# A decoder layer: token remainders reordered at a border between stages, and three of twelve block moves on another engine

### Which function is being tuned?

```python
x = x + attn(layernorm(x), ...)                       # convolution, 16 heads of 64
x = x + xattn(layernorm(x), ctx_4096, mask, ...)      # 32 heads of 128, the stage touched here
x = x + ffn(layernorm(x), ...)                        # 8 low-rank experts with a softmax router

# xattn, per head h, batch b of 8, 128 tokens each
h_q = rmsnorm(hidden) @ w_q.T ; h_k = kv @ w_k.T ; h_v = kv @ w_v.T
score = softmax(where(mask, h_q @ h_k.T + position_bias, -inf))
out = hidden + (score @ h_v) @ w_out.T
```

### What was edited?

ScalarE makes nine of the twelve moves in the last group's quarters 57 to 59 and VectorE the other three, behind `turn_blocks` and ahead of its own four blocks. At the border, the third step of T3's first sum goes behind the mask operation of quarter 1, T1's second remainder goes ahead of the first query remainders, T4's second and T3's first remainder go from inside quarter 1 to its end, and the remainders of two output weights (`group_rest(10, 12)`) from inside quarter 1 to the end of quarter 2. ScalarE rounds T3's first half in quarter 1 ahead of its moves and no longer behind the values of quarter 0.

```diff
 def moves(c):                                   # ScalarE
+                end = isinstance(c, int) and c > 8 * (GROUPS - 1)
                 for i in range(P // SQ):
                     for j in range(P // SQ):
-                        if i != j:
+                        if i != j and not (end and i == 0):
                             ins = nc.scalar.copy(pt_b[j * SQ:(j + 1) * SQ, :, i * SQ:(i + 1) * SQ],
                                                  turned_in[i * SQ:(i + 1) * SQ, j, :, :])
...
 def quarter(g, q, back, tail=False):            # ScalarE
+                elif isinstance(c, int) and c == 1:
+                    token_hi("T3", 0, t3_raw, 3)
                 if not tail:
                     if not (isinstance(c, int) and c == 0):
                         moves(c)
...
-                if isinstance(c, int) and c < 2:
-                    token_hi("T3", c, t3_raw, 3 * c + 3)
+                if isinstance(c, int) and c == 1:
+                    token_hi("T3", 1, t3_raw, 6)
...
-            def third_sum(kt):                  # VectorE
+            def third_sum(kt, first=0, end=3):
...
+                for k in range(first, end):
+                    if k:
+                        dve.wait_ge(t3_raw, 3 * kt + k)
+                    nc.vector.tensor_tensor(t, *steps[k]).then_inc(t3_raw, 1)
...
 def quarter(g, q, back, front, adds=None):      # VectorE, behind the mask operation
                     if isinstance(c, int) and c == 1:
-                        token_lo("T4", 1, 6)
-                        token_lo("T3", 0, 7)
-                        group_rest(10, 12)
+                        third_sum(0, 2, 3)
...
                 if turn:
                     turn_blocks(c)
+                    if end:
+                        dve.wait_ge(xb_rdy, c + 1)
                 if back and not placed and turn:
                     low_half(c)
                 if turn:
-                    own_blocks()
+                    own_blocks(end)
...
-            def own_blocks():
+            def own_blocks(more=False):
+                if more:
+                    for j in range(1, P // SQ):
+                        nc.vector.tensor_copy(pt_b[j * SQ:(j + 1) * SQ, :, 0:SQ], turned_in[0:SQ, j, :, :])
...
 def group(g):                                   # VectorE, behind quarter_end(g, q)
                     if isinstance(c, int) and c == 1:
+                        token_lo("T4", 1, 6)
+                        token_lo("T3", 0, 7)
                         third_sum(1)
+                    elif isinstance(c, int) and c == 2:
+                        group_rest(10, 12)
...
             quarter(0, 0, False, True)
             token_lo("T2", 0, 2)
             token_lo("T4", 0, 3)
-            third_sum(0)
+            third_sum(0, 0, 2)
+            token_lo("T1", 1, 4)
             quarter_end(0, 0)
-            token_lo("T1", 1, 4)
             token_lo("T2", 1, 5)
             group(0)
```

More of the change, by code:

```diff
@@ L1478, in token_lo @@
                     .then_inc(tx_lo, 1)
-            def third_sum(kt):
+            def third_sum(kt, first=0, end=3):
                 t = tx_raw["T3"]
-                if kt:
+                if kt and first == 0:
                     dve.wait_ge(tx_lo, 7)
[L1485 to L1489, removed]
+                steps = [(x_part(1, 1, kt, 0), x_part(0, 1, kt, 0), ALU.subtract), (t, x_part(1, 1, kt, 1), ALU.add),
+                         (t, x_part(0, 1, kt, 1), ALU.subtract)]
+                for k in range(first, end):
+                    if k:
+                        dve.wait_ge(t3_raw, 3 * kt + k)
+                    nc.vector.tensor_tensor(t, *steps[k]).then_inc(t3_raw, 1)
             def query_lo(name, r):
```

### Where does the old version spend its time?

How to read it: one execution, slowest core, us unless ns; L and a number is a source line. 1 busy time by engine, 2 the same in 40 slices (tenths; PEclk the granted TensorE clock), 3 DMA queues, 4 the chain that set the end, 5 groups by cost and what they waited for, 6 DMA issues and landing times.

```text
span 995.5 us, 18146 instructions
## 1 busy us (share of the span) xinstructions
PE 973.3 (98%) x5256; PEld 811.7 (82%) x5256; DVE 755.5 (76%) x2237; ACT 623.5 (63%) x2014; POOL 355.1 (36%) x366
## 2 busy tenths in 40 slices
PE   8999998999999998999999999999999999999897
PEld 7877776788888887888888888888888888888775
DVE  7338788797888788777878778778778678687665
ACT  3127767534353367867867777777777777776642
POOL 2606724665656392420421421421331232131100
PEclk9999999999999999999999999999999999999999
DMA  7201101354444453333433423433432433433102
GB/s 249 64 21 44 54 12 43 118 201 152 167 156 162 148 187 123 128 124 118 140 108 130 154 101 128 144 106 117 160 113 82 164 114 107 148 116 120 64 22 85
DMA packets 70461, 116.81 MB, mean 117 GB/s; under 512 B 9216, under 2 KB 16384, under 8 KB 70400
## 3 DMA queue, kind: packets, MB, share of 16 engines
q1 hardware_dynamic: 68208, 115.39, 34.3%
q10 hardware_dynamic: 2192, 0.67, 0.3%
HBM read 80.91 MB, written 35.13 MB: 117 GB/s over the span
## 4 chain that ended last, share of the span: by engine, by line
PE 89%; DVE 6%; ACT 3%; issue 1%; DMA 0%; SPq 0%; POOL 0%; DVEq 0%; POOLq 0%
PE bank L1752 24%; PE bank L1753 24%; PE bank L1754 24%; PE bank L2032 5%; PE bank L2049 5%; PE bank L1848 2%; PE bank L1887 2%; PE bank L1857 1%; ACT sc L1026 1%; ACT pt L1046 1%; PE bank L2136 1%; DVE sc L1573 1%; PE bank L1760 1%; DVE r_a L1477 0%; DMA acc<-in_x 0%
## 5 line engine op out<-in xcount | busy, mean ns | idle before, releaser
L1046 ACT COPY pt<-blocks 32x128 f32<-32x128 f32 x720 | 213.5, 297 | 59.3 <-DVE blocks L1610 51.6
L561 POOL TENSOR_TENSOR bm<-maskb,pb 128x512 f32<-128x512 bf16 x64 | 79.1, 1237 | 294.2 <-DVE nmx L1550 294.2
L1026 ACT ACTIVATE sc<-sc,nmx 128x128 f32<-128x128 f32 x256 | 99.6, 390 | 71.0 <-DVE nmx L1550 70.3
L1550 DVE CUSTOM_DVE_ANT_0 sc<-bank,bm 128x128 f32<-128x128 f32 x256 | 58.8, 285 | 83.8 <-issue 82.2
L1752 PE MATMUL bank<-r_q,r_c 128*128 128x512 f32 x256 | 105.5, 412 | 1.3 <-ACT vals L1088 1.3
L1752 PE MATMUL bank<-r_q,r_o 128*128 128x512 f32 x256 | 100.7, 394 | 3.0 <-DVE r_o L1592 2.9
L1753 PE MATMUL bank<-r_q,r_c 128*128 128x512 f32 x256 | 100.0, 391 | 0.0
L1754 PE MATMUL bank<-r_q,r_c 128*128 128x512 f32 x256 | 99.9, 390 | 0.0
L1754 PE MATMUL bank<-r_q,r_o 128*128 128x512 f32 x256 | 99.7, 390 | 0.0
L1753 PE MATMUL bank<-r_q,r_o 128*128 128x512 f32 x256 | 99.6, 389 | 0.0
L1503 DVE TENSOR_TENSOR sc<-sc,bank 128x512 f32<-128x512 f32 x98 | 66.0, 685 | 21.5 <-PE bank L1754 21.5
(11 more groups left out here) (266 smaller groups left out, 2614.8 us busy)
## 6 DMA issues: line engine op xcount, KB each, us to landing
queries<-sc SPq DMA_DIRECT2D x62, 256.0 KB, 2.1
ring<-in_xv SPq DMA_DIRECT2D x32, 256.0 KB, 2.7
ring<-in_xk SPq DMA_DIRECT2D x32, 256.0 KB, 2.8
kt<-keys SPq DMA_DIRECT2D x32, 256.0 KB, 2.6
ring<-in_xo SPq DMA_DIRECT2D x32, 256.0 KB, 3.4
kt_b<-keys SPq DMA_DIRECT2D x32, 256.0 KB, 2.7
qt<-queries SPq DMA_DIRECT2D x31, 256.0 KB, 2.8
pt<-queries SPq DMA_DIRECT2D x31, 256.0 KB, 3.0
```

The source lines that it names most:

```text
L561: nc.gpsimd.tensor_tensor(bm[:, q % 2, :, :], maskb[:, HB * n:HB * n + HB, :], pb[:, h, :].unsqueeze(1).broadcast_to((P, HB, P)), ALU.add)\
L1026: nc.scalar.activation(t, t, ACT.Exp, scale=-1.0, bias=nmx[:, 0, b:b + 1], accum_out=sums[:, 0, b:b + 1]).then_inc(xs_exp, 1)
L1046: ins = nc.scalar.copy(pt_b[j * SQ:(j + 1) * SQ, :, i * SQ:(i + 1) * SQ], turned_in[i * SQ:(i + 1) * SQ, j, :, :])
L1550: nc.vector.tensor_tensor_reduce(scb[:, b, :], SX[:, b * P:(b + 1) * P], bm[:, q % 2, b, :], -1.0, BIG, ALU.add, ALU.min, nmx[:, 0, b:b + ...
```

### How long did it take before?

| | before |
|---|---|
| time, median of 3 | 997.73 us |
| profiled execution | 997.64 us, span 995.5 us |
| TensorE matmul busy | 973.3 us (98%) |
| VectorE busy | 755.5 us (76%) |
| ScalarE busy | 623.5 us (63%) |
| GpSimd busy | 355.1 us (36%) |
| TensorE busy, VectorE busy, 360 to 380 us | 17.97 and 19.79 of 20 us |
| TensorE busy, VectorE busy, 380 to 400 us | 19.23 and 17.40 of 20 us |
| granted TensorE clock | 1.00 in these stretches |

### What happened to the run time?

Change in run time: +0.5%.

| | before | after |
|---|---|---|
| time, median of 5 | 997.52 us (997.16 to 997.89) | 1002.99 us (1001.50 to 1003.05) |
| span of the profiled execution | 995.5 us | 1001.2 us |

The kernel became slower: ratio 1.005, 95% interval 1.0037 to 1.0063, 5.5 us in the medians and 5.7 us in the spans.

What follows compares the result with a forecast made beforehand. The prediction took TensorE, busy for 98% of the span, to bound the kernel. From 997.7 us it took 1.4 at the border and 1.2 in the last group, giving 995.1 us, range 994.2 to 996.3.

Steps and rivals of the forecast that it cites:

- The step that failed: Border, from its start to head 2's scores: only the two splits (1.28 us) leave VectorE's queue, which has no idle time.
- The rival that it named for slower: Last group: copies cost twice a transpose, r_o becomes late, border's waits only move to head 2; 998.8 us; slower 0.03.
- The gain at the border: Border between keys and heads: 2.4 us of TensorE waits go, the next r_o limits the gain; 1.4 us counted.
- both waits: Border: TensorE's waits for ScalarE's copy of the values (1.28 us) and for r_o (1.11 us) go.
- The gain in the last group: Quarters 57 to 59: nine moves end 0.92 us earlier, three copies on VectorE run beside them; 1.2 us gained.
- the exponentials of head 58: Last group: VectorE's copies push later work back, so these start about 0.2 us later than before.

### Why was the prediction wrong?

The prediction was 995.1 us, faster; the kernel took 1002.99 us against 997.52, a ratio of 1.005.

**The main cause.** The change moved two splits on VectorE (the remainders of two output weights) from quarter 1 to the end of quarter 2. They free two places of the ring into which the next weights are loaded. SyncE issues all these loads in one queue in program order, and it had the four ring loads of the next group ahead of the keys of head 3. Until the splits were done at 392.5 us, no keys were issued; they landed at 398, where TensorE could have used them at 391.8. It waited 6.91 us and then ran at half its clock, for 2.67 us more. With the splits' move as the only edit to the kernel before, the kernel took 1003.32 us against 996.33; with the whole change, but SyncE's four ring loads issued behind the keys of heads 3 and 4, 993.58 us against the same 996.33.

**The step that failed.** The prediction said that "only the two splits (1.28 us) leave its queue", and treated their leaving as pure relief for VectorE: it put the cost of making them later at nothing, without a reason. It asked which work VectorE would do when, and not who waits for the work that left. The output products of heads 2 and 3 need these weights late, and that was in order; the engine that needed them early was SyncE, which needs not the result but the place, and behind which stood a load with nothing to do with either. The kernel before held the warning: the issues of its four ring loads already spanned 10.47 us, because they waited for these splits (done at 379.55), and the keys left at 379.96, right behind the last of them. They landed 3.3 us later, at about 383.3, and were used at 394: some 10.8 us of slack, where the splits now ended 12.9 us later. SyncE's queue wasn't among the rows that the prediction rested on.

**The rival that it named for slower** was another: the three copies on VectorE at twice a transpose's cost, 998.8 us. They cost 0.68 us for the three, less than three of the transposes beside them (0.94).

**The gain at the border** was counted as 1.4 us and measured 1.95 us (from the first query product to head 1's r_o, 19.93 us before and 17.98 us after). The mechanism was right: both waits went, that for the values' copy (1.28 us) and that for head 0's r_o (1.11 us), and the bound became head 1's r_o, where TensorE waits 0.94 us after. The surplus of some 0.5 us fits VectorE's instructions that now run once GpSimd is done: the two remainders of T4 and T3 took 3.22 us in one run beside GpSimd's additions before the change, and 1.29 us at their new place. With the splits' move as the only edit the stretch took 18.71 us, 1.22 less, which is about the splits' own 1.28. With the splits put back in quarter 1 and the rest reordered, nothing was gained (19.93 us again), since the splits then took 3.26 us beside GpSimd; so the 1.95 us hang on the splits being gone from that stretch. The Trainium skill, "SBUF — State Buffer", section "SBUF: two separate sides", tells of one port pair of the on-chip memory that VectorE and GpSimd take in turns, held for a whole instruction; a VectorE operation with two inputs in that memory takes it only against a GpSimd operation that reads the memory. By that rule the same splits should be slow only where such a GpSimd operation runs, and these two traces agree, 3.26 against 1.28 us.

**The gain in the last group** was counted as 1.2 us and is 1.18 us up to the transposes of head 60, and 1.24 us with the moves as the only edit (in the times of that kernel, 995.72 against 996.15 us, the gain isn't clear of the noise). Its steps were roughly right: the exponentials of head 58 start 0.4 us later, counted from the scores of head 57 (0.2 was predicted), and at the products with the values of heads 57, 58 and 59 the gain is 0.9, 0.5 and 1.2 us (0.8, 0.7 and 1.2 predicted).

**The clock** wasn't in the prediction, as no wait of several microseconds was. The granted clock fell from 1.00 to 0.50 inside the wait for the keys. With that wait filled by 28 products of no use, the keys just as late, it stayed at 1.00, and the next quarter took 10.23 us in place of 12.64. The Trainium skill, "TensorE: Matmul & The Clock Gate", section "Loop structure matters more than you think", gives as its bad example a loop that waits long for a transfer before each matmul, which then runs cold. This trace agrees: the clock was at 0.50 from inside the single wait of 6.91 us until about 404 us, some 5 us of work behind it.

So the sum without the failed step was near: with SyncE's ring loads issued later the changed kernel took 993.58 us, 2.75 us under its kernel before (interval 1.4 to 3.4), where the prediction had 2.6. That it is so near is partly luck: the traces show 1.95 and 1.2 us for the two terms, and the first was 0.5 us larger than predicted.

### What carries over to other kernels?

When an operation is moved later, list every wait on its semaphore, also those that free a buffer, and for each wait in a queue of issues read what stands behind it: one load that can't start holds every load after it, however ready it is. In the profile, a run of four issues that spans 10 us holds a hidden wait, and its slack is the distance from the landing of the next load to its use (10.8 us here). A wait of several microseconds on TensorE can cost more than its length: in the two kernels that had one, 6.91 us cost 9.6 and 6.3 us cost 8.7.

### What did the runs show of the hardware that was not expected?

- A load behind two ring loads that could not start stayed in SyncE's queue for some 22 us, though its own buffer was free: with the ring loads behind them, the same keys were issued at 370.66 and not at 392.85.
- VectorE's split of two 128x512 tiles took 3.26 us beside GpSimd's additions and 1.28 us where GpSimd was done.
- The granted clock fell to 0.50 within a wait of 6.91 us and stayed there into the work behind it; in a wait of the same cause filled with products it stayed at 1.00, at nearly the same density of transfers (383 against 408 GB/s).
- The same load of keys took 2.6 us from issue to landing with the queue reordered, 3.3 us in the kernel before, and 5.1 us where it left together with the loads held behind it.
- Three 32x128 copies on VectorE took 0.68 us, against 0.92 us for three of the same moves on ScalarE (3.68 us for twelve).
